# First attention of a two-layer transformer: its loop written out, four buffers for the copied probabilities, and another order on TensorE

## The chip, the cores and the metric

The kernel runs on one core of one Trainium2 chip. The metric is device time in microseconds (us) for the whole program; the value given is the median of three runs. A profile is one more execution, recorded by the hardware profiler.

Engine names in the rows: PE is TensorE (PEld its weight loads), DVE is VectorE, ACT is ScalarE, POOL is GpSimd, SP is SyncE, which here only issues transfers.

## The reference

Two post-norm transformer layers on an input of 4 x 512 x 512 float32. The edited part is the first layer's attention: 32 query heads and 8 key heads of 16 columns, rotary positions, causal. For each query row only the 128 largest scores are kept before the softmax:

```python
draft = einsum('bhqd,bhkd->bhqk', qr, kr) + causal
_, draft_indices = top_k(draft, 128)
mask = full(neg).at[..., draft_indices].set(0.0)       # and causal again
scores = einsum('bhqd,bhkd->bhqk', qr, kr) / sqrt(16) + mask
out = einsum('bhqk,bhkd->bhqd', softmax(scores), v)    # then @ Wo.T
```

A feed-forward layer with 4-bit weights, a windowed attention and a feed-forward layer with four low-rank experts follow; none of them is edited.

## The kernel before, in words

`attend_layer0` (L553) works on 32 groups; a group is one batch entry and one key head with its four query heads (R0 = 4). The 512 query rows of a group are four tiles of 128, and they make three units (KINDS = 3): tiles 0 and 1 together, tile 2, tile 3. Four groups, 12 units, make a turn (UNITS = 12), and there are eight turns.

A unit passes through stages. TensorE computes the scores into PSUM (`scores`, L694, with the causal mask added by L699). VectorE takes each row's largest score and its mean and variance (`statistics`, L766 and L770). ACT computes exponentials (`exponentials`, L965). GpSimd guesses a threshold for each row (`first_guess`, L899 to L912) and corrects it (`correct`, L921 to L930) after each of four counts of the entries above it, which ACT makes (`count_above`, L983). VectorE makes the exact count and finds the bound that keeps 128 (`below`, `select`, L781 to L815), asks TensorE for the number of rows that this did not settle (`sum_unsure`, L743), reads it into a register (`finish`, L846 to L848) and jumps over the code of `select_again` (L820) when it is zero; when it is not, it redoes that head by sixteen rounds of eight maxima. Then the kept probabilities go, chunk by chunk of 128 x 128 for each of the four heads, through three steps: TensorE transposes them (`turn`, L717) into one of two PSUM banks of `ps_t`, ACT copies them to `pT` in SBUF (`probs_out`, L996), and TensorE multiplies them with the values into `ps_o` (`attend`, L735). A unit has three or four chunks (CHUNKS). ACT last copies the product out (`output`, L1004).

The stages of one step belong to different units: a step of unit u runs scores for unit u + 9, exponentials for u + 8, counts for u + 7 to u + 4, exact counts for u + 2, and transposes and products for u. Each engine runs its part in an order that is written by hand, and the engines meet by semaphores alone. TensorE's order in a step, and ACT's:

```python
has(sum_unsure, 1)
has(turn(0), 0); has(turn(1), 0); has(scores, 9)
has(attend(0), 0); has(turn(2), 0); has(attend(1), 0); has(turn(3), 0)
has(attend(2), 0); has(attend(3), 0)
...
has(exponentials, 8); has(probs_out(0), 0); has(probs_out(1), 0)
has(count_above(3), 4); has(probs_out(2), 0); has(count_above(2), 5)
has(probs_out(3), 0); has(count_above(1), 6); has(count_above(0), 7); has(output, 0)
```

(Several lines of the source stand on one here.) `turns` (L646) emits nine steps that fill the pipeline, then a hardware loop (`Fori`) over seven turns whose body is 12 steps, then the last turn's 12 steps. Inside the loop the values that semaphores are waited for are worked out in registers. SP loads the next group's queries and keys in a loop of its own (L673) when the scores of an earlier group are done.

Of the kernel before, what the change touches and what calls it, by code (L numbers as in the profile page):

```python
# [7 lines left out]
ACT = mybir.ActivationFunctionType  # L8
# [8 lines left out]
P = 128  # L17
# [9 lines left out]
HD0 = D // H0  # L27
R0 = H0 // G0
# [33 lines left out]
def after(k, unit=1):  # L62


    return unit * k + START
# [487 lines left out]
def attend_layer0(nc, a, ident, ident16, v_all, q_dram, k_dram, o_all, rsum, first):  # L553
# [5 lines left out]
    KINDS = 3  # L559
    GROUPS = NB * G0  # L560
    IN_TURN = 4
    UNITS = KINDS * IN_TURN
    TURNS = GROUPS // IN_TURN
    SLOTS = UNITS
    KEPT = 2 * KINDS
    ROUNDS = KEEP // TOP
    AHEAD = 9
    PARTS = ([(0, 0), (1, P)], [(2, 0)], [(3, 0)])
    CHUNKS = ([(0, 0), (1, 0), (1, 1)], [(2, kb) for kb in range(3)], [(3, kb) for kb in range(4)])
    PER_GROUP = sum(len(c) for c in CHUNKS)  # L570
    with ExitStack() as ctx:
# [30 lines left out]
        unsure = m.sbuf("unsure", [P, R0 + 1])  # L602
        ones = m.sbuf("ones", [P, 1])
        unsure_int = m.sbuf("unsure_int", [1, R0 + 1], I32)
        pT = m.sbuf("pT", [P, 2, R0 * P])
        ps_s = m.psum("ps_s", [P, R0, S])
        ps_t = m.psum("ps_t", [P, 2, R0 * P])
        ps_o = m.psum("ps_o", [P, 512])
# [18 lines left out]
        pool_passed = m.sem("pool_passed")  # L627
        kept = m.sem("kept")
        turned = m.sems("turned")
        pT_out = m.sems("pT_out")  # L630
        attended = m.sems("attended")
        scaled = m.sem("scaled")

        block = ctx.enter_context(nc.Block())
# [5 lines left out]

        def chunk(ii, u, x):

            local = u // KINDS * PER_GROUP + sum(len(CHUNKS[k]) for k in range(u % KINDS)) + x
            return local % 2, ii * (IN_TURN * PER_GROUP // 2) + local // 2

        def turns(eng, step):  # L646

            def run(ii, u, last):  # L650
                def at(ahead):
                    v = u + ahead
                    if v < 0 or (last and v >= UNITS):
                        return None
                    return (ii + 1, v - UNITS) if v >= UNITS else (ii, v)

                def has(stage, ahead):
                    unit = at(ahead)
                    if unit:
                        stage(*unit)  # L660
                step(has, at, u)

            for u in range(-AHEAD, 0):
                run(0, u, False)
            with eng.Fori(0, TURNS - 1) as ii:
                for u in range(UNITS):
                    run(ii, u, False)
            for u in range(UNITS):
                run(TURNS - 1, u, True)

        @block.sync
        def _(sp):
            with sp.Fori(1, GROUPS // 2) as ii:  # L673
                for s in range(2):

                    sp.wait_ge(scored, ii * (4 * KINDS) + 2 * KINDS * (s - 1))
                    load_heads(sp, q_dram, k_dram, qT, kT, ii * 2 + s, s, heads_in[s])

        @block.tensor
        def _(pe):  # L680
            start_ahead(pe, heads_in, *attended)
            pe.wait_ge(consts_ready, 6 + SLOTS)

            def scores(ii, u):
                g, s, n = u // KINDS, u // KINDS % 2, ii * UNITS + u
                if u % KINDS == 0:
                    pe.wait_ge(heads_in[s], after(ii * (IN_TURN // 2) + g // 2, 16 * HEAD_LOADS))
                for h in range(2):
                    pe.wait_ge(exped, after(n * 2 + h - 1))
                    for j in (2 * h, 2 * h + 1):  # L690
                        rows = slice(j % 2 * (P // 2), (j % 2 + 1) * (P // 2))
                        for qt, col in PARTS[u % KINDS]:
                            L = (qt + 1) * P
                            nc.tensor.matmul(ps_s[:, j, col:col + L], qT[rows, s, j // 2, qt * P:(qt + 1) * P],  # L694
                                             kT[rows, s, 0:L], start=(col == 0), stop=False, skip_group_check=True)
                    for j in (2 * h, 2 * h + 1):
                        for qt, col in PARTS[u % KINDS]:
                            diagonal = slice(col + qt * P, col + (qt + 1) * P)
                            last = nc.tensor.matmul(ps_s[:, j, diagonal], ident16[:], mask[:], start=False, stop=True,  # L699
                                                    skip_group_check=True)  # L700
                    last.then_inc(scored, 1)

            def turn(x):

                def stage(ii, u):
# [3 lines left out]
                    bank, c = chunk(ii, u, x)  # L709

                    rows = exps[u] if qt == 0 else probs[u % KEPT]
                    if x == 0:
                        pe.wait_ge(exped, after(2 * (ii * UNITS + u + 1)))
                        pe.wait_ge(kept, ii * UNITS + u + 1)
                    pe.wait_ge(pT_out[bank], after(c))
                    for j in range(R0):
                        last = nc.tensor.transpose(ps_t[:, bank, j * P:(j + 1) * P],  # L717
                                                   rows[:, j, kb * P:(kb + 1) * P], ident[:])
                    last.then_inc(turned[bank], 1)
                return stage  # L720

            def attend(x):

                def stage(ii, u):
                    chunks, i = CHUNKS[u % KINDS], ii * IN_TURN + u // KINDS
                    if x >= len(chunks):
                        return
                    qt, kb = chunks[x]
                    col = (qt - chunks[0][0]) * R0 * HD0
                    bank, c = chunk(ii, u, x)  # L730
                    if x == 0:
                        pe.wait_ge(scaled, after(ii * UNITS + u))
                    pe.wait_ge(pT_out[bank], after(c + 1))
                    for j in range(R0):
                        last = nc.tensor.matmul(ps_o[:, col + j * HD0:col + (j + 1) * HD0], pT[:, bank, j * P:(j + 1) * P],  # L735
                                                v_all[:, i, kb, :], start=(x == 0 and j == 0),
                                                stop=(kb == qt), skip_group_check=True)
# [20 lines left out]
            turns(pe, step)  # L758

        @block.vector  # L760
        def _(dve):
# [98 lines left out]
                has(statistics, 9)  # L860

            dve.wait_ge(consts_ready, 6 + SLOTS)
            turns(dve, step)

        @block.gpsimd
        def _(pool):
# [80 lines left out]
                move(3, moved_near, at, u % 2)  # L947
                move(1, moved_far, at, u % 2)

            turns(pool, step)  # L950

        @block.scalar
        def _(act):
            start_ahead(act, exped, pT_out, scaled)

            def exponentials(ii, u):
                n, i = ii * UNITS + u, ii * IN_TURN + u // KINDS
# [31 lines left out]
            def probs_out(x):  # L989
                def stage(ii, u):  # L990
                    if x >= len(CHUNKS[u % KINDS]):
                        return
                    bank, c = chunk(ii, u, x)
                    act.wait_ge(turned[bank], c + 1)
                    act.wait_ge(attended[bank], after(c))
                    nc.scalar.activation(pT[:, bank, :], ps_t[:, bank, :], ACT.Copy).then_inc(pT_out[bank], 1)  # L996
                return stage

            def output(ii, u):
                chunks, i = CHUNKS[u % KINDS], ii * IN_TURN + u // KINDS  # L1000
                bank, c = chunk(ii, u, len(chunks) - 1)
# [14 lines left out]
                has(count_above(0), 7)  # L1016
                has(output, 0)

            turns(act, step)

# [1089 lines left out]
```

## Time and profile before

| what | value |
|---|---|
| median of 3 runs | 3564.83 us (3561.39 to 3565.06) |
| profiled execution | 3563.31 us, around a span of 3561.5 us |
| busy over the span | PE 3033.4 us (85%), PEld 2359.9 (66%), DVE 2034.5 (57%), ACT 1801.9 (51%), POOL 1189.6 (33%) |

The shares are means over stages with different limits. First attention lies between about 104 us, its first scores, and 1,545 us, its last output copy, and TensorE's granted clock is far lower there than in the second half. A granted clock of 0.5 is half of full speed. "issue" as a releaser means that the engine waited for nothing that the profile shows. An ACTIVATE with an accumulated result is followed by a short ACTIVATION_READ_ACCUMULATOR.

### The profile page before, as it was taken

The page shows a single profiled execution, that of the slowest core. Times are in us where ns is not written, and L with a number is a line of the kernel's source. Part 1 is how long each engine was busy: PE and PEld are TensorE (multiplying, and loading weights), DVE is VectorE, ACT ScalarE, POOL GpSimd, SP SyncE. Part 2 cuts the span into 40 slices and gives each one's busy share as a digit, 9 for nine tenths or more (in the row PEclk, how much of TensorE's full clock was granted, in tenths as well). Part 3 has the DMA queues.
Part 4 walks back from the last instruction along what each step waited for, and adds up shares of the span by engine and source line. Part 5 has one row for each costly group of instructions (what it writes and reads, how often), then busy time and mean ns, then how long its engine had stood idle before and what let it go on. Part 6 is the DMA issues. An engine that isn't in the chain of part 4 may idle for free. (4 is left out here: it accounts for less than half of the span.)

```text
span 3561.5 us, 49097 instructions
## 1 busy us (share of the span) xinstructions
PE 3033.4 (85%) x13997; PEld 2359.9 (66%) x13997; DVE 2034.5 (57%) x4778; ACT 1801.9 (51%) x4816; POOL 1189.6 (33%) x3421
## 2 busy tenths in 40 slices
PE   7277777777777767778999998999999999999989
PEld 6166666666666656754444445888888888888864
DVE  7498888888888889876111112443433433433435
ACT  3799999999999979811100002232332332232221
POOL 3677777777777757501000000100100110010000
PEclk9555555555555555557999999999999999999989
DMA  5100000000000000012000000000000000000001
GB/s 172 55 26 21 19 19 19 19 18 19 19 19 19 19 18 10 1 68 79 9 0 0 0 0 36 18 30 0 29 12 18 12 18 29 12 18 12 1 16 48
DMA packets 41417, 85.05 MB, mean 24 GB/s; under 512 B 11508, under 2 KB 11768, under 8 KB 38640
## 3 DMA queue, kind: packets, MB, share of 16 engines
q1 hardware_dynamic: 41204, 83.05, 7.2%
q14 instruction: 182, 1.49, 0.1%
q8 instruction: 31, 0.51, 0.1%
HBM read 68.32 MB, written 14.68 MB: 23 GB/s over the span
## 5 line engine op out<-in xcount | busy, mean ns | idle before, releaser
L983 ACT ACTIVATE a_junk_act<-a_exps,a_thr 128x256 bf16<-128x256 f32 (+2 forms) x1536 | 922.8, 612 | 1.1 <-POOL a_thr L930 1.1
L735 PEld LDWEIGHTS a_ps_o<-v_all,a_pT 128*128 128x128 f32 x2560 | 573.3, 333 | 14.4 <-ACT x_all L1004 7.6
L735 PE MATMUL a_ps_o<-v_all,a_pT 128*128 (+1 forms) x2560 | 561.4, 366 | 11.4 <-ACT a_pT L996 11.4
L1601 POOL TENSOR_TENSOR a_probs<-a_probs,a_rinv 128x1024 f32<-128x1024 f32 x64 | 121.4, 1898 | 1117.8 <-DVE a_rinv L1627 1117.8
L694 PE MATMUL a_ps_s<-a_kT,a_qT 64*128 64x384 f32 (+3 forms) x512 | 146.0, 616 | 385.1 <-ACT a_exps L965 363.6
L694 PEld LDWEIGHTS a_ps_s<-a_kT,a_qT 64*128 64x128 f32 x512 | 69.2, 296 | 443.4 <-ACT a_exps L965 404.3
L1424 PE MATMUL a_ps_p<-a_xT_high,a_w_low 128*128 128x512 f32 (+1 forms) x768 | 316.9, 413 | 6.9 <-DVE a_w_low L1612 6.9
L1540 ACT ACTIVATE a_probs<-a_probs 128x1024 f32<-128x1024 f32 x64 | 67.8, 1060 | 497.6 <-DVE a_probs L1620 497.6
L983 ACT ACTIVATION_READ_ACCUMULATOR a_junk_act<-a_exps,a_thr 128x1 f32 x1536 | 306.1, 199 | 0.0
L1653 DVE TENSOR_TENSOR x_all<-a_ps_y,x_all 128x512 f32<-128x512 f32 (+1 forms) x128 | 88.5, 692 | 380.0 <-PE a_ps_y L1506 380.0
L1427 PE MATMUL a_ps_p<-a_xT_high,a_w_high 128*128 128x512 f32 (+1 forms) x768 | 301.3, 392 | 0.0
L1425 PE MATMUL a_ps_p<-a_xT_low,a_w_high 128*128 128x512 f32 (+1 forms) x768 | 300.4, 391 | 0.0
L717 PE MATMUL a_ps_t<-ident_sb,a_probs 128*128 128x128 f32 x1152 | 300.1, 428 | 0.0
L965 ACT ACTIVATE a_exps<-a_ps_s,a_nmax 128x128 f32<-128x128 f32 (+3 forms) x512 | 234.1, 524 | 44.5 <-DVE a_stats L770 39.5
L766 DVE TENSOR_REDUCE a_nmax<-a_ps_s 128x4 f32<-128x512 f32 (+3 forms) x128 | 187.7, 1488 | 103.2 <-PE a_ps_s L699 102.9
L717 PEld LDWEIGHTS a_ps_t<-ident_sb,a_probs 128*128 128x128 f32 x1152 | 244.2, 243 | 2.5
L1632 DVE TENSOR_TENSOR a_oT_low<-a_ps,a_oT_high 128x512 fp32r<-128x512 f32 x128 | 82.5, 686 | 267.2 <-ACT a_oT_high L1550 267.2
L996 ACT ACTIVATE a_pT<-a_ps_t 128x512 f32<-128x512 f32 x320 | 180.3, 598 | 72.9 <-PE a_ps_t L717 72.8
L815 DVE SCALAR_TENSOR_TENSOR a_probs<-a_exps,a_bound 128x384 f32<-128x384 f32 (+2 forms) x384 | 214.9, 616 | 0.0
L786 DVE SCALAR_TENSOR_TENSOR a_probs<-a_exps,a_thr 128x384 f32<-128x384 f32 (+2 forms) x384 | 211.7, 616 | 0.0
L781 DVE TENSOR_SCALAR_CACHE_REDUCE a_junk<-a_exps,a_thr 128x384 uint8<-128x384 f32 (+2 forms) x384 | 211.0, 608 | 0.0
L1502 PE MATMUL a_ps_y<-a_wo_high,a_oT_low 128*128 128x512 f32 x512 | 199.9, 390 | 2.5 <-DVE a_oT_low L1632 2.5
(219 smaller groups left out, 6121.3 us busy)
## 6 DMA issues: line engine op xcount, KB each, us to landing
a_qT<-q_scratch SPq DMA_DIRECT2D x256, 64.0 KB, 1.9
a_loaded<-in_w1T SPq DMA_DIRECT2D x8, 1536.0 KB, 6.3
a_kT<-k_scratch SPq DMA_DIRECT2D x256, 32.0 KB, 1.7
a_loaded<-in_wo1T SPq DMA_DIRECT2D x8, 1024.0 KB, 4.8
xT_all<-in_qw_gu SPq DMA_DIRECT2D x4, 1376.0 KB, 5.7
p_xT<-in_xT SPq DMA_DIRECT2D x16, 256.0 KB, 6.3
q_scratch<-p_high SPq DMA_DIRECT2D x16, 256.0 KB
q_scratch<-p_low SPq DMA_DIRECT2D x16, 256.0 KB
```

Of the source, the lines that this page charges most:

```text
L694: nc.tensor.matmul(ps_s[:, j, col:col + L], qT[rows, s, j // 2, qt * P:(qt + 1) * P], kT[rows, s, 0:L], start=(col == 0), stop=False, skip ...
L717: last = nc.tensor.transpose(ps_t[:, bank, j * P:(j + 1) * P], rows[:, j, kb * P:(kb + 1) * P], ident[:])
L735: last = nc.tensor.matmul(ps_o[:, col + j * HD0:col + (j + 1) * HD0], pT[:, bank, j * P:(j + 1) * P], v_all[:, i, kb, :], start=(x == 0 an ...
L781: last = nc.vector.tensor_scalar(junk[:, j, 0:L], exps[u][:, j, col:col + L], thr[:, u, j:j + 1], None, ALU.is_ge, ALU.add, accum_out=exac ...
L786: last = nc.vector.scalar_tensor_tensor(out=probs[u % KEPT][:, j, :], in0=row, scalar=thr[:, u, j:j + 1], in1=row, op0=ALU.is_lt, op1=ALU. ...
L815: last = nc.vector.scalar_tensor_tensor(out=probs[u % KEPT][:, j, :], in0=row, scalar=bound[:, j, 1:2], in1=row, op0=ALU.is_gt, op1=ALU.mu ...
L965: last = nc.scalar.activation(exps[u][:, j, col:col + L], ps_s[:, j, col:col + L], ACT.Exp, bias=nmax[:, u, x, j:j + 1], **sums)
L983: last = nc.scalar.activation(junk_act[:, c, j, 0:L], exps[u][:, j, col:col + L], ACT.Sign, bias=thr[:, u, j:j + 1], scale=-1.0, accum_out ...
L1424: nc.tensor.matmul(ps_p[:, n % 2, :], w_low[:, k, cols], xT_high[:, k, b, :], start=(k == 0), stop=False)
L1425: nc.tensor.matmul(ps_p[:, n % 2, :], w_high[:, k, cols], xT_low[:, k, b, :], start=False, stop=False)
L1427: last = nc.tensor.matmul(ps_p[:, n % 2, :], w_high[:, k, cols], xT_high[:, k, b, :], start=False, stop=(k == KC - 1))
L1502: nc.tensor.matmul(ps_y[:, t % 2, :], oT_low[:, j, rows], wo_high[:, j, :], start=(j == 0), stop=False)
```

## The change

The number of buffers in `pT` goes from two to four, and chunk n of the whole stage uses buffer n % 4. The pairs of semaphores `pT_out` and `attended`, one for each PSUM bank, become one each, counted over all chunks. On TensorE the transposes of chunk 2 stand ahead of the products of chunk 0, and those of chunk 3 ahead of the products of chunk 1. `turns` no longer emits a hardware loop: all 96 steps, and the nine ahead of them, are written out on each engine, and SP's loop over groups too, so that every wait is for a constant.

```diff
+    PT = 4
-        pT = m.sbuf("pT", [P, 2, R0 * P])
+        pT = m.sbuf("pT", [P, PT, R0 * P])
-        pT_out = m.sems("pT_out")
-        attended = m.sems("attended")
+        pT_out = m.sem("pT_out")
+        attended = m.sem("attended")
...
-            local = u // KINDS * PER_GROUP + sum(len(CHUNKS[k]) for k in range(u % KINDS)) + x
-            return local % 2, ii * (IN_TURN * PER_GROUP // 2) + local // 2
+            n = ii * IN_TURN * PER_GROUP + u // KINDS * PER_GROUP + sum(len(CHUNKS[k]) for k in range(u % KINDS)) + x
+            return n, n % 2, n // 2
...
-            for u in range(-AHEAD, 0):
-                run(0, u, False)
-            with eng.Fori(0, TURNS - 1) as ii:
-                for u in range(UNITS):
-                    run(ii, u, False)
-            for u in range(UNITS):
-                run(TURNS - 1, u, True)
+            for n in range(-AHEAD, TURNS * UNITS + behind):
                 def has(stage, ahead):
-                    unit = at(ahead)
+                    unit = at(n + ahead)
                     if unit:
                         stage(*unit)
-                step(has, at, u)
+                step(has, lambda ahead: at(n + ahead), n % UNITS)
...
-            with sp.Fori(1, GROUPS // 2) as ii:
-                for s in range(2):
-                    sp.wait_ge(scored, ii * (4 * KINDS) + 2 * KINDS * (s - 1))
-                    load_heads(sp, q_dram, k_dram, qT, kT, ii * 2 + s, s, heads_in[s])
+            for i in range(2, GROUPS):
+                sp.wait_ge(scored, 2 * KINDS * (i - 1))
+                load_heads(sp, q_dram, k_dram, qT, kT, i, i % 2, heads_in[i % 2])
...
-                    pe.wait_ge(pT_out[bank], after(c))
+                    if n >= 2:
+                        pe.wait_ge(pT_out, n - 1)
...
-                    pe.wait_ge(pT_out[bank], after(c + 1))
+                    pe.wait_ge(pT_out, n + 1)
-                    last.then_inc(attended[bank], 1)
+                    last.then_inc(attended, 1)
...
                 has(scores, 9)
+                has(turn(2), 0)
                 has(attend(0), 0)
-                has(turn(2), 0)
+                has(turn(3), 0)
                 has(attend(1), 0)
-                has(turn(3), 0)
                 has(attend(2), 0)
                 has(attend(3), 0)
...
-                    act.wait_ge(attended[bank], after(c))
-                    nc.scalar.activation(pT[:, bank, :], ps_t[:, bank, :], ACT.Copy).then_inc(pT_out[bank], 1)
+                    if n >= PT:
+                        act.wait_ge(attended, n - PT + 1)
+                    nc.scalar.activation(pT[:, n % PT, :], ps_t[:, bank, :], ACT.Copy).then_inc(pT_out, 1)
...
-                act.wait_ge(attended[bank], after(c + 1))
+                act.wait_ge(attended, n + 1)
```

## Rows read from the trace of the kernel before

**Rows 1.** The page: busy tenths in 40 slices of the span, ACT and granted clock.
```profile
ACT  3799999999999979811100002232332332232221
...
PEclk9555555555555555557999999999999999999989
```

**Rows 2.** Windows: from:to, length, then each engine's busy us, clock, DMA share, GB/s.
```profile
418.00:590.00 172.00, 130.12 (x630) 114.13 (x628) 150.04 (x445) 163.60 (x513) 126.51 (x407) 0.50 0.07 19
...
1520.00:1545.00 25.00, 24.96 (x119) 23.89 (x117) 8.40 (x25) 6.47 (x12) 0.00 (x0) 0.50 0.00 1
```

**Rows 3.** Waits from 418 to 590 us, by engine: us in total, times, longest us.
```profile
ACT a_pT L996 <- PE a_ps_t L717: 7.4, 8, 1.1
ACT a_exps L965 <- issue: 1.0, 1, 1.0
...
DVE a_nmax L766 <- PE a_ps_s L699: 10.5, 7, 3.3
DVE a_missing L795 <- DVE a_unsure_int L846: 7.1, 9, 0.8
DVE a_missing L795 <- issue: 3.3, 3, 1.1
...
PE a_ps_s L694 <- ACT a_exps L965: 37.8, 16, 4.3
...
POOL a_error L921 <- ACT a_junk_act L983: 23.8, 24, 1.8
```

**Rows 4.** Timeline of ACT in two units: start, us, line, operation [idle before <-releaser].
```profile
604.83 1.07 ACT L996 ACTIVATE a_pT<-a_ps_t 128x512 f32<-128x512 f32 x2
...
607.65 0.21 ACT L983 ACTIVATION_READ_ACCUMULATOR a_junk_act<-a_exps,a_thr 128x1 f32 x1
608.91 0.60 ACT L996 ACTIVATE a_pT<-a_ps_t 128x512 f32<-128x512 f32 x1 [1.04 <-PE a_ps_t L717]
...
611.79 0.58 ACT L996 ACTIVATE a_pT<-a_ps_t 128x512 f32<-128x512 f32 x1
...
617.06 0.21 ACT L1004 ACTIVATE x_all<-a_ps_o 128x64 f32 x1
...
622.69 0.22 ACT L983 ACTIVATION_READ_ACCUMULATOR a_junk_act<-a_exps,a_thr 128x1 f32 x1
623.75 0.60 ACT L996 ACTIVATE a_pT<-a_ps_t 128x512 f32<-128x512 f32 x1 [0.85 <-PE a_ps_t L717]
```

**Rows 5.** Timeline of PE in the same two units, and at the drain.
```profile
606.02 1.84 PE L735 MATMUL a_ps_o<-v_all,a_pT 128*128 x8
607.70 1.09 PE L717 MATMUL a_ps_t<-ident_sb,a_probs 128*128 128x128 f32 x4
...
614.40 0.20 PE L743 MATMUL a_ps_f<-a_unsure,a_ones 128*1 128x5 f32 x2
...
620.87 1.83 PE L735 MATMUL a_ps_o<-v_all,a_pT 128*128 x8
622.54 1.09 PE L717 MATMUL a_ps_t<-ident_sb,a_probs 128*128 128x128 f32 x4
...
1482.88 1.86 PE L735 MATMUL a_ps_o<-v_all,a_pT 128*128 128x16 f32 x8 [3.50 <-ACT a_pT L996]
```

**Rows 6.** Waits of ACT from 113 to 1,460 us.
```profile
ACT a_pT L996 <- PE a_ps_t L717: 53.9, 58, 1.1
...
ACT a_exps L965 <- issue: 5.0, 6, 1.0
```

**Rows 7.** Timeline of ACT around the head that is redone.
```profile
1284.02 2.42 ACT L965 ACTIVATE a_exps<-a_ps_s,a_nmax 128x512 f32<-128x512 f32 x4 [18.72 <-DVE a_stats L770]
...
1290.63 0.60 ACT L996 ACTIVATE a_pT<-a_ps_t 128x512 f32<-128x512 f32 x1 [0.83 <-PE a_ps_t L717]
...
1299.50 0.37 ACT L965 ACTIVATE a_exps<-a_ps_s,a_nmax 128x128 f32<-128x128 f32 x1 [0.95 <-DVE a_stats L770]
```

**Rows 8.** Timeline of DVE behind the head that is redone.
```profile
1275.75 0.17 DVE L795 TENSOR_SCALAR a_missing<-a_exact 128x4 f32<-128x4 f32 x1 [3.18 <-issue]
```

More of the change, by code:

```diff
@@ L641, in chunk, with turns, at @@
         def chunk(ii, u, x):
-            local = u // KINDS * PER_GROUP + sum(len(CHUNKS[k]) for k in range(u % KINDS)) + x
-            return local % 2, ii * (IN_TURN * PER_GROUP // 2) + local // 2
[L646 to L655, printed above, removed]
+            n = ii * IN_TURN * PER_GROUP + u // KINDS * PER_GROUP + sum(len(CHUNKS[k]) for k in range(u % KINDS)) + x
+            return n, n % 2, n // 2
+        def turns(step, behind=0):
+            def at(n):
+                return (n // UNITS, n % UNITS) if 0 <= n < TURNS * UNITS else None
+            for n in range(-AHEAD, TURNS * UNITS + behind):
                 def has(stage, ahead):
-                    unit = at(ahead)
+                    unit = at(n + ahead)
                     if unit:
                         stage(*unit)
-                step(has, at, u)
-            for u in range(-AHEAD, 0):
-                run(0, u, False)
-            with eng.Fori(0, TURNS - 1) as ii:
-                for u in range(UNITS):
-                    run(ii, u, False)
-            for u in range(UNITS):
-                run(TURNS - 1, u, True)
+                step(has, lambda ahead: at(n + ahead), n % UNITS)
         @block.sync
         def _(sp):
-            with sp.Fori(1, GROUPS // 2) as ii:
-                for s in range(2):
-                    sp.wait_ge(scored, ii * (4 * KINDS) + 2 * KINDS * (s - 1))
-                    load_heads(sp, q_dram, k_dram, qT, kT, ii * 2 + s, s, heads_in[s])
+            for i in range(2, GROUPS):
+                sp.wait_ge(scored, 2 * KINDS * (i - 1))
+                load_heads(sp, q_dram, k_dram, qT, kT, i, i % 2, heads_in[i % 2])
         @block.tensor
         def _(pe):
-            start_ahead(pe, heads_in, *attended)
+            start_ahead(pe, heads_in)
             pe.wait_ge(consts_ready, 6 + SLOTS)
@@ L708, in stage @@
                     qt, kb = CHUNKS[u % KINDS][x]
-                    bank, c = chunk(ii, u, x)
+                    n, bank, c = chunk(ii, u, x)
                     rows = exps[u] if qt == 0 else probs[u % KEPT]
@@ L729, in stage @@
                     col = (qt - chunks[0][0]) * R0 * HD0
-                    bank, c = chunk(ii, u, x)
+                    n, _, _ = chunk(ii, u, x)
                     if x == 0:
                         pe.wait_ge(scaled, after(ii * UNITS + u))
-                    pe.wait_ge(pT_out[bank], after(c + 1))
+                    pe.wait_ge(pT_out, n + 1)
                     for j in range(R0):
-                        last = nc.tensor.matmul(ps_o[:, col + j * HD0:col + (j + 1) * HD0], pT[:, bank, j * P:(j + 1) * P],
+                        last = nc.tensor.matmul(ps_o[:, col + j * HD0:col + (j + 1) * HD0], pT[:, n % PT, j * P:(j + 1) * P],
                                                 v_all[:, i, kb, :], start=(x == 0 and j == 0),
                                                 stop=(kb == qt), skip_group_check=True)
-                    last.then_inc(attended[bank], 1)
+                    last.then_inc(attended, 1)
                 return stage
@@ L750, in step @@
                 has(scores, 9)
+                has(turn(2), 0)
                 has(attend(0), 0)
-                has(turn(2), 0)
+                has(turn(3), 0)
                 has(attend(1), 0)
-                has(turn(3), 0)
                 has(attend(2), 0)
                 has(attend(3), 0)
-            turns(pe, step)
+            turns(step)
         @block.vector
@@ L862, in _ @@
             dve.wait_ge(consts_ready, 6 + SLOTS)
-            turns(dve, step)
+            turns(step)
         @block.gpsimd
@@ L948, in step @@
                 move(1, moved_far, at, u % 2)
-            turns(pool, step)
+            turns(step)
         @block.scalar
         def _(act):
-            start_ahead(act, exped, pT_out, scaled)
+            start_ahead(act, exped, scaled)
             def exponentials(ii, u):
@@ L992, in stage @@
                         return
-                    bank, c = chunk(ii, u, x)
+                    n, bank, c = chunk(ii, u, x)
                     act.wait_ge(turned[bank], c + 1)
-                    act.wait_ge(attended[bank], after(c))
-                    nc.scalar.activation(pT[:, bank, :], ps_t[:, bank, :], ACT.Copy).then_inc(pT_out[bank], 1)
+                    if n >= PT:
+                        act.wait_ge(attended, n - PT + 1)
+                    nc.scalar.activation(pT[:, n % PT, :], ps_t[:, bank, :], ACT.Copy).then_inc(pT_out, 1)
                 return stage
@@ L1000, in output @@
                 chunks, i = CHUNKS[u % KINDS], ii * IN_TURN + u // KINDS
-                bank, c = chunk(ii, u, len(chunks) - 1)
-                act.wait_ge(attended[bank], after(c + 1))
+                n, _, _ = chunk(ii, u, len(chunks) - 1)
+                act.wait_ge(attended, n + 1)
                 first, last = chunks[0][0], chunks[-1][0]
@@ L1017, in step @@
                 has(output, 0)
-            turns(act, step)
+            turns(step)
 class Norm:
```

## The prediction

> **What bounds the kernel now.** The page's slices come first: they show where the changed code runs. Each slice is 3561.5 / 40 = 89 us. ACT is busy for 0.9 or more in all slices from the third to the sixteenth but one, from 178 us to about 1,425, and TensorE's granted clock stands at 0.5 there, the lower of its two levels [rows 1]. That is the first attention; nothing outside it is edited. Next, the busy times of one stretch of 172 us inside it, beside the waits of the same stretch [rows 2, 3]. Its length is one turn of the loop (12 units, four groups of heads), to within 1 us. ACT is busy for 163.60 us of 172, and its named waits are 7.4 + 1.0 us: together 172.0, so ACT has no other gap. The other engines wait for ACT: TensorE 37.8 us for the exponentials (L965), GpSimd 23.8 us for the counts (L983). VectorE waits 10.5 us for scores, which themselves wait for ACT's exponentials, so all else it does, small pauses included, fills at most 172 - 10.5 = 161.5 us. The order of the engines by work per turn is therefore ACT 163.6, VectorE 161.5, TensorE at most 172 - 37.8 = 134.2. What a shorter ACT turn is worth ends at VectorE's 161.5, and the reader should keep that 2.1 us margin in mind.
>
> Then ACT's own timeline, to see what the 7.4 us are [rows 4]. In a unit with four chunks ACT copies chunks 0 and 1 (604.83), counts four rows of 256 (done at 607.65 + 0.21 = 607.86), and then sits 1.04 us until chunk 2 is transposed. In the next unit the same wait is 0.85 us. In the third, whose count is over 512 columns, there is none: eight waits in twelve units. TensorE's timeline says why the chunk is late [rows 5]: after the scores it does the products of chunk 0 (606.02), and only then, at 607.70, the transposes of chunk 2; ACT starts its copy 608.91 - 607.70 = 1.21 us after they start. The other unit has the same distance, 623.75 - 622.54 = 1.21.
>
> **The change, part by part.** *The order on TensorE.* The transposes of chunk 2 move ahead of the products of chunk 0, so they can start at 606.02 in place of 607.70, if their wait is met: it asks that chunk 0 was copied (the PSUM bank is the same), which ended about 605.4, in the middle of the pair of copies at 604.83. The products that start at 606.02 now wait for that same copy. Then chunk 2 is ready for ACT at 606.02 + 1.21 = 607.23, and ACT comes for it at 607.86: 0.63 to spare, and the 1.04 goes. In the next unit 620.87 + 1.21 = 622.08 against 622.69 + 0.22 = 622.91: 0.83 to spare, and the 0.85 goes.
>
> What is late next? Chunk 3 now follows the products of chunk 0: at the long durations of the rows 606.02 + 1.09 + 1.84 + 1.21 = 610.16, and ACT, 1.04 earlier than at 611.79, asks for it at 610.75: 0.59 to spare. The products of chunk 0 are 1.09 later, but what TensorE does after the scores stays the same work and ends where it did, at 614.40; ACT's output copy (L1004), which needs the last product, moves from 617.06 to 616.02 and has 1.4 us left after the last short matmul. No other queue is passed: no DMA moves, and the head loads on SP wait for the same scores as before.
>
> *Four buffers of copied probabilities.* Without them the early transposes would not help: with two, the copy of chunk 2 must wait for the products of chunk 0, now behind those transposes. With four it waits for chunk n - 4, products of the unit before, over long since. No instruction is added; I cost it at nothing, and it is part of what the order gains. The joint semaphores count the same events in an order that each issuing engine already keeps: nothing.
>
> *The loop written out.* ACT pauses once per turn at its exponentials with nothing that released it, 1.0 us in this stretch; six such pauses in the stage make 5.0 us [rows 6]. They recur at the distance of a turn, so I take them for the jump back, and they go. Waits on constants need no register arithmetic; ACT shows no gap left that it could shorten: nothing. The price of reading about three times as much code (105 unit steps written out in place of 9 + 12 + 12 = 33) is not in the trace. Its lower bound is nothing: the last turn is written out already, and ACT shows no pause of that kind in it. Its upper bound is the worst pause after a jump (below). I take nothing.
>
> *The sum.* From the start to 1,460 us ACT waits 53.9 us for transposes and 5.0 us at the turns [rows 6]. Two of the 58 waits will give nothing: where VectorE redoes one head, ACT stands 18.72 us for statistics and 0.95 us in the next unit, and the chunk waits just ahead of these (the 1.04 kind and the 0.83) only lengthen them [rows 7]. So 53.9 - 1.04 - 0.83 + 5.0 = 57.0 us. Behind 1,482.88 TensorE runs almost without a break (24.96 busy of the last 25 us), where the new order issues the same work: no gain; its clock stays at 0.50 even there [rows 2, 5]. The profiled execution took 3563.31 us around a span of 3561.5, and becomes 3506.3; it lies 1.5 under the median of the runs, so the forecast for the median is 3564.83 - 57.0 = 3507.8, about 3508.
>
> **Does VectorE allow it?** A turn shrinks to 163.6 us, VectorE needs at most 161.5: it waits 2.1 us a turn in place of 10.5. Behind the redone head it has no lead and regains only 0.5 us per group; a further loss of 1 or 2 us there is in the range, not in the sum.
>
> **The rivals.** *VectorE becomes the bound (13 in 100).* Per unit it pauses 0.79 us between the flag it reads and the next instruction (9 in the stretch), and 1.1 us in three others [rows 3]. Were all twelve 1.1, its turn would be 161.5 + 9 x 0.31 = 164.3, 0.7 above ACT's, 6 us in eight turns: 3514. If closer overlap slowed it by 2% (3.2 us), 1.1 us a turn, 9 us: 3517; a few times that reaches 3535. For it: the margin is 1.3%. Against: waiting less for scores adds no work.
>
> *The wait moves (5 in 100).* A spare of 0.59 to 0.83 us could prove too short, if a transpose ahead of products takes longer than one behind them; half of the gain at the chunks would be left: 3508 + 26 = 3534. Against: the distance of 1.21 is the same in both kinds of unit.
>
> *No change that can be told (4 in 100).* The pipeline could be held by a ring through VectorE and TensorE, ACT being only full along with it: 3565. Against: both wait for ACT in every group.
>
> *Slower (4 in 100): code that is jumped over.* Every written-out unit carries the code for redoing a head, which VectorE jumps over when nothing is flagged. After the one redo its next instruction came 3.18 us late [rows 8] in place of 0.79. If the jump cost that in every unit, VectorE's turn would be 161.5 + 12 x 2.4 = 190 us, 18 more than now, 8 x 18 = 144: about 3709. It decides from about 0.9 us more per unit (172 - 161.5 = 10.5 over twelve). Against: the loop's body already holds the same code twelve times, and there the jump costs 0.79, or 1.1 in a quarter of the units; the distance jumped does not change. The Trainium skill, Runtime: NRT & Kernel Launch, section Instruction fetch mechanics, says that code is fetched ahead in sequence only and that a taken jump out of the fetched window waits for a fetch. By that rule this rival is real wherever the target lies outside, and the turn's jump back always pays; the trace agrees with the second part (1.0 us on ACT) and shows the first only as the 0.3 us in a quarter of the units.
>
> **How the numbers follow.** The likeliest case (74 in 100) is 57 us less, between 3502 (every listed wait goes, and a microsecond or two more at the drain) and 3514. The range of eight in ten reaches down to 3500 and up to 3525, over most of the first rival. A measurement of this kernel tells about 0.2% (7 us) from no change. Faster by more: 0.74 + 0.13 + 0.05 = 0.92, and I say 0.91; within 0.2%: 0.04; slower: 0.05.
>
> **What would show it.** In the changed profile ACT should wait almost nowhere for transposes before its last exponentials, ACT's pauses at each turn's distance should be gone, and a group should take about 41.0 us in place of 43.0. VectorE's waits for scores should shrink from 10.5 to about 2 us a turn, and the stop of 18.7 us at the redone head should stay, about 1 us longer. The prediction is wrong if ACT's gaps reappear ahead of its exponentials (VectorE the bound), ahead of chunk 3 or the output (the wait moved), or if VectorE's pause behind the flag grows.

## The result: 1.8% faster, a little more than the range allowed

The changed kernel takes 3497.43 us (median of 4 runs, 3495.39 to 3499.87), the kernel before 3563.36 us on the same chip (median of 4, 3561.39 to 3565.06). The ratio is 0.9816, with a 95% interval from 0.9803 to 0.9828. The gain is 65.9 us, where 57.0 were forecast, and the median lies 2.6 us below the low end of the range. The profiled execution took 3499.87 us around a span of 3498.1; against the profiled execution before, 3563.31, that is 63.4 us.

The page of the changed kernel, its slices of ACT and the granted clock, beside [rows 1]:

```profile
ACT  3799999999999899502000003222222322332221
...
PEclk9555555555555555559999999999999999999989
```

ACT's full stretch ends about two thirds of a slice sooner (a slice is 87 us now), and everything behind it looks as it did. The next view is the windows over one turn's worth of work inside that stretch, which is now 164 us where [rows 2] had 172; the columns are those of [rows 2].

```profile
418.00:582.00 164.00, 130.85 (x632) 114.68 (x632) 151.10 (x450) 164.00 (x521) 127.65 (x408) 0.50 0.08 20
```

ACT is busy for all of it. The waits of the same stretch, beside [rows 3], and then those of ACT alone from 100 to 1,400 us, beside [rows 6]:

```profile
PE a_ps_s L680 <- ACT a_exps L952: 32.7, 16, 3.7
POOL a_error L908 <- ACT a_junk_act L970: 16.1, 15, 1.5
DVE a_missing L782 <- DVE a_unsure_int L833: 8.5, 11, 0.8
...
DVE a_nmax L753 <- PE a_ps_s L685: 2.0, 7, 0.4
DVE a_missing L782 <- issue: 1.1, 1, 1.1
```

```profile
ACT a_exps L952 <- DVE a_stats L757: 41.4, 5, 19.8
```

The reader should see three things. In the stretch ACT has no wait at all; up to 1,400 us the waits for transposes and the six pauses at the turns are gone (of the 58 waits in [rows 6], 57 lie there and one at the start of the drain, defined below), and only the waits for statistics are left. VectorE's wait for scores fell from 10.5 us to 2.0, the margin that the prediction worked out as 2.1. And VectorE's pause behind the flag is as it was, 0.8 us, or 1.1 now and then: jumping over the redone code costs no more when it is written out.

ACT's timeline in one unit with four chunks, the kind at 604.83 in [rows 4]: start, duration, line, operation.

```profile
622.21 2.67 ACT L952 ACTIVATE a_exps<-a_ps_s,a_nmax 128x384 f32<-128x384 f32 x4
624.07 1.78 ACT L984 ACTIVATE a_pT<-a_ps_t 128x512 f32<-128x512 f32 x2
...
626.50 1.22 ACT L970 ACTIVATE a_junk_act<-a_exps,a_thr 128x256 bf16<-128x256 f32 x1
626.90 0.91 ACT L970 ACTIVATION_READ_ACCUMULATOR a_junk_act<-a_exps,a_thr 128x1 f32 x1
627.07 1.22 ACT L984 ACTIVATE a_pT<-a_ps_t 128x512 f32<-128x512 f32 x1
...
629.96 1.21 ACT L984 ACTIVATE a_pT<-a_ps_t 128x512 f32<-128x512 f32 x1
...
635.22 0.84 ACT L992 ACTIVATE x_all<-a_ps_o 128x64 f32<-128x64 f32 x1
```

And TensorE's in the same unit, beside [rows 5]:

```profile
625.97 1.06 PE L704 MATMUL a_ps_t<-ident_sb,a_probs 128*128 128x128 f32 x4
626.83 1.73 PE L722 MATMUL a_ps_o<-v_all,a_pT 128*128 128x16 f32 x8
628.39 1.09 PE L704 MATMUL a_ps_t<-ident_sb,a_probs 128*128 128x128 f32 x4
629.28 5.14 PE L722 MATMUL a_ps_o<-v_all,a_pT 128*128 128x16 f32 x24
634.35 0.20 PE L730 MATMUL a_ps_f<-a_unsure,a_ones 128*1 128x5 f32 x2
```

The transposes of chunk 2 (625.97) now stand ahead of the products of chunk 0 (626.83), and ACT goes from its count at 626.90 to the copy at 627.07. The output copy comes at 635.22, 0.87 us behind the start of the last short matmul, and waits for nothing.

For the sizes below I use three distances of each profile: a **group** (from one group's first 384-column exponentials to the next group's), the **stage** (the first group's such start to the last group's) and the **drain** (from there to the last output copy). Before, they are 42.97 us (43.75 to 44.05 where a turn ends), 1327.36 and 102.18; after, 40.79 to 40.89, 1264.34 and 101.11. So 63.0 us came from the stage and 1.1 from the drain; the stage began 0.6 later. One group stands apart: that of the head that is redone takes 62.91 us before and 63.45 after.

### The profile page after: what moved, and what is told of

It is laid out like the page before. It is cut to its first block and busy times, and to the rows that moved or that the text cites. A ratio compares the mean times of both kernels' runs of the same rounds, so it can differ in the third digit from the quotient of the medians.

```text
span 3498.1 us, 46478 instructions
## 1 busy us (share of the span) xinstructions
PE 3026.2 (87%) x13965; PEld 2355.9 (67%) x13997; DVE 2030.6 (58%) x4778; ACT 1795.2 (51%) x4816; POOL 1179.0 (34%) x3421
## 5 line engine op out<-in xcount | busy, mean ns | idle before, releaser
L970 ACT ACTIVATE a_junk_act<-a_exps,a_thr 128x256 bf16<-128x256 f32 (+2 forms) x1536 | 1016.5, 1097 | 1.7 <-POOL a_thr L917 1.7
L970 ACT ACTIVATION_READ_ACCUMULATOR a_junk_act<-a_exps,a_thr 128x1 f32 x1536 | 831.7, 684 | 0.0
L722 PEld LDWEIGHTS a_ps_o<-v_all,a_pT 128*128 128x128 f32 x2560 | 557.0, 331 | 1.3 <-ACT a_pT L984 1.3
L722 PE MATMUL a_ps_o<-v_all,a_pT 128*128 128x16 f32 x2560 | 544.1, 365 | 1.2 <-ACT a_pT L984 1.2
L952 ACT ACTIVATE a_exps<-a_ps_s,a_nmax 128x128 f32<-128x128 f32 (+3 forms) x512 | 278.9, 995 | 41.4 <-DVE a_stats L757 41.4
L984 ACT ACTIVATE a_pT<-a_ps_t 128x512 f32<-128x512 f32 x320 | 287.0, 1075 | 15.8 <-PE a_ps_t L704 15.8
L704 PEld LDWEIGHTS a_ps_t<-ident_sb,a_probs 128*128 128x128 f32 x1152 | 229.9, 230 | 14.1 <-ACT a_pT L984 11.6
```

Of the source, the lines that this page charges most:

```text
L952: last = nc.scalar.activation(exps[u][:, j, col:col + L], ps_s[:, j, col:col + L], ACT.Exp, bias=nmax[:, u, x, j:j + 1], **sums)
L970: last = nc.scalar.activation(junk_act[:, c, j, 0:L], exps[u][:, j, col:col + L], ACT.Sign, bias=thr[:, u, j:j + 1], scale=-1.0, accum_out ...
L984: nc.scalar.activation(pT[:, n % PT, :], ps_t[:, bank, :], ACT.Copy).then_inc(pT_out, 1)
```

## The experiments

Three questions: what is the order worth by itself and the loop by itself; are four buffers needed; and how near is VectorE. Three more runs, at the end, are about the drain. The kernel before took 3564.1 us (median of 13 runs) on each of the two chips of the first eight, 3564.82 (9 runs) on that of the last three. Stage and drain are those of one profiled execution each.

| kernel | median (range), us | ratio to before (interval) | group | stage | drain |
|---|---|---|---|---|---|
| 1 new order, loops kept | 3508.56 (3506.96–3509.0) | 0.9842 (0.9829–0.9856) | 40.79, turn ends 43.5 | 1278.33 | 98.30 |
| 2 written out, old order | 3555.56 (3554.25–3556.92) | 0.9976 (0.9966–0.9985) | 42.93 | 1320.61 | 102.33 |
| 3 change, two buffers | 3548.52 (3546.67–3549.68) | 0.9956 (0.9941–0.9972) | 42.67 | 1313.66 | 98.97 |
| 4 change, three buffers | 3496.37 (3493.67–3499.05) | 0.9811 (0.9796–0.9826) | 40.77–40.87 | 1263.68 | 98.60 |
| 5 order, only ACT written out | 3494.46 (3493.54–3496.26) | 0.9805 (0.9789–0.9822) | 40.77–40.87 | 1263.74 | 98.45 |
| 6 order, only ACT's and SP's loop kept | 3512.03 (3510.74–3512.83) | 0.9852 (0.9836–0.9869) | 40.79, turn ends 43.5 | 1278.47 | 101.10 |
| 7 change, more work on VectorE | 3531.9 (3529.91–3535.59) | 0.991 (0.9894–0.9927) | 41.6–42.0 | 1296.02 | 102.22 |
| 8 before, the same work on VectorE | 3566.55 (3565.21–3569.22) | 1.0006 (0.9996–1.0015) | 42.98, turn ends 43.8–44.3 | 1330.04 | 103.48 |
| 9 change, old order in the last nine units | 3499.93 (3497.94–3500.8) | 0.982 (0.9803–0.9836) | 40.79–40.92 | 1264.46 | 101.59 |
| 10 old order, new in the last nine units | 3553.31 (3551.88–3556.72) | 0.9969 (0.9957–0.9982) | 42.93 | 1320.85 | 101.86 |
| 11 the change again | 3497.18 (3494.96–3499.47) | 0.981 (0.9794–0.9827) | 40.79–40.90 | 1264.45 | 101.11 |

### 1. The order and four buffers, loops kept

```diff
--- before
+    PT = 4
-        pT = m.sbuf("pT", [P, 2, R0 * P])
+        pT = m.sbuf("pT", [P, PT, R0 * P])
-            return local % 2, ii * (IN_TURN * PER_GROUP // 2) + local // 2
+            return local % 2, ii * (IN_TURN * PER_GROUP // 2) + local // 2, local % PT
...
-                has(attend(0), 0)
                 has(turn(2), 0)
-                has(attend(1), 0)
+                has(attend(0), 0)
                 has(turn(3), 0)
+                has(attend(1), 0)
...
-                    act.wait_ge(attended[bank], after(c))
-                    nc.scalar.activation(pT[:, bank, :], ps_t[:, bank, :], ACT.Copy).then_inc(pT_out[bank], 1)
+                    act.wait_ge(attended[bank], after(c - 1))
+                    nc.scalar.activation(pT[:, buf, :], ps_t[:, bank, :], ACT.Copy).then_inc(pT_out[bank], 1)
```

> The hardware loops stay; only the order on TensorE and the four buffers change. Theory A (a pause that goes gives its listed idle time and about 0.1 us more, because ACT's next instruction otherwise starts about 0.1 us before the recorded end of the one ahead): a group inside a turn takes 40.8 to 40.9 us as in the changed kernel, the group at a turn's end about 0.95 longer, so 6 x 0.95 = 6 us more than the changed kernel: about 3503. Theory B (the gain beyond the listed idle time comes from the written-out code, register arithmetic that ACT no longer does): a group takes 42.97 - 1.88 = 41.1 us and the time is about 3511.

3508.56 us, a gain of 55.5. Within a turn the group is 40.79 us, as in the change, so the order does all of it there, and no part of the gain comes from waits on constants. But the turn ends did not behave. ACT's waits over the stage, and its timeline at one turn end:

```profile
ACT a_exps L966 <- issue: 12.4, 12, 1.3
```

```profile
344.54 0.63 ACT L984 ACTIVATION_READ_ACCUMULATOR a_junk_act<-a_exps,a_thr 128x1 f32 x1
344.63 1.02 ACT L997 ACTIVATE a_pT<-a_ps_t 128x512 f32<-128x512 f32 x1
...
349.90 0.65 ACT L1005 ACTIVATE x_all<-a_ps_o 128x64 f32 x1
351.72 1.27 ACT L966 ACTIVATE a_exps<-a_ps_s,a_nmax 128x512 f32<-128x512 f32 x2 [1.17 <-issue]
353.73 1.27 ACT L966 ACTIVATE a_exps<-a_ps_s,a_nmax 128x512 f32<-128x512 f32 x2 [0.74 <-issue]
```

The kernel before at the same place:

```profile
357.30 0.21 ACT L1004 ACTIVATE x_all<-a_ps_o 128x64 f32 x1
357.49 1.26 ACT L965 ACTIVATE a_exps<-a_ps_s,a_nmax 128x512 f32<-128x512 f32 x2
359.50 1.26 ACT L965 ACTIVATE a_exps<-a_ps_s,a_nmax 128x512 f32<-128x512 f32 x2 [0.75 <-issue]
```

Before, ACT paused once at a turn, in the middle of its exponentials. Now it pauses there and ahead of them as well: twelve pauses, 12.4 us, in place of six and 5.0. Theory A had put a turn end at 0.95 us; its time is 5.6 us too low. The turn's last group is 43.39 to 43.57 us, 2.6 to 2.8 longer than the others; before it was 0.8 to 1.1 longer.

### 2. Written out, old order and two buffers

```diff
--- after
-    PT = 4
+    PT = 2
...
-                has(turn(2), 0)
                 has(attend(0), 0)
-                has(turn(3), 0)
+                has(turn(2), 0)
                 has(attend(1), 0)
+                has(turn(3), 0)
```

> Only the loops are written out; two buffers and the old order on TensorE. Theory A: a group takes 42.97 us everywhere, and only the six longer groups (0.86 to 1.07 each) shrink: 5.8 us less than before, about 3557.5. Theory B: every group is some 0.2 us shorter as well, 42.75, and the time is about 3551.

3555.56 us, a gain of 8.5, two more than theory A's 3557.5 allowed. ACT's waits for transposes are all there and the pauses at the turns are not:

```profile
ACT a_pT L984 <- PE a_ps_t L704: 52.6, 58, 1.0
```

The stage is 6.75 us shorter than before. Of the 8.5 in the median the other 2 are not settled by the profile: its drain is 102.33, as before, and its execution was the slowest of nine, 6.4 us below the profiled execution before.

### 3 and 4. Two and three buffers

```diff
--- after
-    PT = 4
+    PT = 2      # kernel 3
+    PT = 3      # kernel 4
```

> Written out and with the new order, but with two buffers. My step says that the buffers are what lets the order work: the copy of chunk 2 must wait for the products of chunk 0, now behind the transposes of chunk 2, and so starts 606.02 + 0.89 + 1.73 + about 0.2 = 608.84, where it started at 608.91 before: ACT waits again, and the time is that of the written-out loop alone, 3555 to 3560. The rival (two buffers are enough, the order alone does it): 3497.

> Written out and with the new order, with three buffers. The copy of chunk n then waits for products n - 3. By the times of the changed kernel chunk 3 needs the products of chunk 0, done some 2 us ahead of it, and chunk 2 those of the unit before: no new wait, 3497 as with four. If a third buffer is not enough, chunk 3 waits in every third unit, and a group takes over 41 us.

With two buffers 3548.52 us: nearly all of the order's gain is gone, and the wait is where the prediction put it, on the products:

```profile
ACT a_pT L984 <- PE a_ps_o L722: 45.4, 58, 0.8
```

I had expected 3555 to 3560; at 0.8 us the wait is somewhat shorter than the one it replaces, so 7 us more were left. With three buffers the result is that of four.

### 5 and 6. Whose loop it is

Kernel 5 is kernel 1 with ACT's turns alone written out. Kernel 6 writes out TensorE's, VectorE's and GpSimd's and keeps ACT's.

```diff
--- kernel 1
-        def turns(eng, step):
+        def turns(eng, step, written=False):
...
+            if written:
+                for ii in range(TURNS - 1):
+                    for u in range(UNITS):
+                        run(ii, u, False)
+            else:
+                with eng.Fori(0, TURNS - 1) as ii:
+                    for u in range(UNITS):
+                        run(ii, u, False)
...
-            turns(act, step)
+            turns(act, step, True)       # kernel 5; kernel 6: for pe, dve and pool instead
```

> New order and four buffers; only ACT's loop is written out, the other engines keep theirs. Theory C (the 2.6 to 2.7 us that the groups at a turn's end take longer with the loops kept are ACT's own jump back): every group takes 40.8 to 40.9 us and the time is that of the changed kernel, 3497 to 3500. Theory D (it is the jump of another engine, which ACT feels as a late result, or the loads that SP issues): those groups stay some 2 us longer, and the time is about 3508.

> The reverse: new order, four buffers, all engines' steps written out but ACT's (SP keeps its own loop too). Theory C: six groups of 43.4 to 43.6 us and about 3508, as with all loops kept. Theory D: groups of 40.8 to 40.9 us throughout and 3497.

Kernel 5 is as fast as the change, even below the 3497 to 3500 expected, and ACT has no pause at a turn. Kernel 6 keeps them all, at 3512.03 us where about 3508 was expected; its stage is that of kernel 1, its drain 2.8 us longer:

```profile
ACT a_exps L971 <- issue: 12.6, 12, 1.4
```

So the pauses are ACT's own jump back, and the loops of the other engines cost nothing that can be told.

### 7 and 8. How near VectorE is

One more operation on VectorE in each unit, into a tile that nobody reads. It is extra work; the outputs are the same.

```diff
--- after (kernel 7), before (kernel 8)
+        pad = m.sbuf("pad", [P, S])
...
+                row = exps[u][:, 0, col:col + L]
+                nc.vector.scalar_tensor_tensor(out=pad[:, 0:L], in0=row, scalar=thr[:, u, 0:1], in1=row,
+                                               op0=ALU.is_lt, op1=ALU.mult)
```

> The changed kernel with one more instruction per unit on VectorE (a masked multiply of one row into a tile that nothing reads; 0.40, 0.53 or 0.66 us by the unit's width, 6.4 us in a turn). If ACT leaves VectorE only the 2.0 us a turn that its waits for scores show, a turn grows by about 4.4 us and the time by some 33 us: about 3530. If VectorE is not the next bound: 3497.

> The same instruction added to the kernel before, where VectorE waits 10.5 us a turn: hidden, 3564, give or take the microsecond that the stop at the redone head may grow by. If VectorE shared the bound with ACT already, the time grows by 6.4 us a turn, some 50 us.

In the change it costs 34.5 us, and ACT now waits for VectorE's statistics 32 times, where the change has 5:

```profile
ACT a_exps L956 <- DVE a_stats L758: 70.1, 32, 25.0
```

Four groups take 167.1 to 167.6 us there (the first four 41.62 + 41.95 + 42.00 + 42.00), 3.6 to 4.1 more than the change's 163.5, where 4.4 were expected; VectorE, which waited 2.0 us in the change, waits for no scores there. Not all of the 34.5 is this: the redone head's group alone is 68.55 us long in place of 63.45. In the kernel before the same work is hidden (1.0006, an interval that holds 1): VectorE's waits for scores shrink from [rows 3]'s 10.5 us to

```profile
DVE a_nmax L767 <- PE a_ps_s L700: 4.3, 4, 2.0
```

The same addition is free in the one kernel and costs 1% in the other. That is the margin of 10.5 and of 2.0 us a turn.

### 9, 10 and 11. The drain

The drains in the table did not fit the prediction: with the new order (kernels 1 and 3 to 6, and the change) they scatter from 98.3 to 101.1 us, with the old one (before, kernel 2) they are 102.2 and 102.3. Kernels 7 and 8, with more work on VectorE, are left aside here. The changed kernel's windows show where its granted clock left 0.50, and TensorE's timeline what followed:

```profile
1440.00:1445.00 5.00, 3.79 (x18) 3.68 (x18) 4.90 (x23) 3.21 (x9) 1.69 (x8) 0.50 0.00 0
...
1455.00:1460.00 5.00, 3.14 (x26) 3.04 (x24) 4.22 (x13) 0.94 (x3) 0.00 (x0) 0.84 0.00 0
1460.00:1465.00 5.00, 1.61 (x9) 1.57 (x10) 4.90 (x16) 0.33 (x1) 0.00 (x0) 0.50 0.00 0
```

```profile
1463.39 0.19 PE L730 MATMUL a_ps_f<-a_unsure,a_ones 128*1 128x5 f32 x2 [5.25 <-DVE a_unsure L797]
```

```diff
--- after
+                if at(9) is None:            # kernel 9; kernel 10: is not None
+                    has(attend(0), 0)
+                    has(turn(2), 0)
+                    has(attend(1), 0)
+                    has(turn(3), 0)
+                else:
                     has(turn(2), 0)
                     has(attend(0), 0)
                     has(turn(3), 0)
                     has(attend(1), 0)
```

> The change, but in the last nine units, where no scores are left, TensorE keeps the old order. Question: from the last 384-column exponentials to the last output the kernel before took 102.2 us, with a granted clock of 0.50 throughout, and the kernels with the new order took 98.3 to 101.1 us, with a clock above 0.5 in pieces. Theory A (the new order within those last units makes the pieces with the higher clock): the drain goes back to about 102.2 us at 0.50, and the median is 1 to 3 us above the change's. Theory B (what ran ahead decides, or chance): 98 to 101 us with clocks above 0.5, and the change's time.

> The change, with four buffers and all written out, but the old order up to the last nine units and the new order only there. Theory A (the order in the last units): the drain is 98 to 101 us with a clock above 0.5 in pieces, and the median 1 to 4 us below the 3555.6 of the kernel that only writes out, some of it from three or so pauses of 1 us that the last units hold. Theory B: about 102.2 us at 0.50, and 3555 or so; four buffers with the old order gain nothing.

> The change itself once more, for the scatter of its drain. If the length of the drain belongs to the execution and not to the kernel, it differs from the 101.1 us of the first profile by a microsecond or more, and by two or three if the clock's pieces fall elsewhere; if it belongs to the kernel, 101.1 again. Median 3497.

The change run again has the same windows, and all of its drain, at 0.50:

```profile
1455.00:1460.00 5.00, 5.00 (x26) 4.69 (x26) 4.22 (x11) 2.02 (x4) 0.00 (x0) 0.50 0.00 0
1460.00:1465.00 5.00, 5.00 (x26) 4.86 (x26) 4.90 (x15) 0.72 (x2) 0.00 (x0) 0.50 0.00 0
```

Yet its drain is 101.11 us, as in the first profile. So the same kernel can have the higher clock in one execution and not in another, and in the first profile it bought nothing: TensorE ran ahead and stood 5.25 us until VectorE's sums came. Where a piece at a higher clock comes late in the drain (windows of 5 us at 0.82 from 1,464 us in kernel 4, 0.81 at the same place in kernel 5, 0.78 from 1,479 us in kernel 1, 0.75 from 1,513 us in kernel 3), the drain is 98.3 to 99.0.

Kernels 9 and 10 stood at 0.50 through the drain too, with 101.59 and 101.86 us. So at 0.50 the drain is 102.2 to 102.3 with the old order throughout, 101.6 to 101.9 with either mixture, and 101.1 with the new one: the order saves 1.1 us there at most. The medians go the way of theory A (kernel 9 is 2.75 us above kernel 11, kernel 10 is 2.2 below kernel 2), but the ranges overlap, and kernel 10's profile, with the new order in the last units and the clock at 0.50, is what A said would not be. No profile with the old order in the last units shows the higher clock, and some with the new order do. That the order makes it more likely would fit both; with one profile of each kernel it stays open.

## Why the gain was larger than predicted

**Right, step by step.** ACT bounds the stage, and takes its shorter turn in full. The new order removes both kinds of wait, in all 58 places, and the spare at chunk 3 and at the output held. Four buffers cost nothing, and without more than two the order is worth little (kernel 3); that three would do (kernel 4) was not considered. At the redone head the two waits that go do lengthen the stop, as forecast: its listed idle time grows by 19.85 + 1.84 - 18.72 - 0.95 = 2.02 us [rows 7], where 1.87 were deducted. The group grows by 0.5 us besides (62.91 to 63.45), inside the 1 or 2 us that the prediction left to the range:

```profile
1228.27 2.42 ACT L952 ACTIVATE a_exps<-a_ps_s,a_nmax 128x512 f32<-128x512 f32 x4 [19.85 <-DVE a_stats L757]
...
1243.70 0.37 ACT L952 ACTIVATE a_exps<-a_ps_s,a_nmax 128x128 f32<-128x128 f32 x1 [1.84 <-DVE a_stats L757]
```

VectorE did not become the bound: 2.0 us a turn are left, and kernel 7 shows what comes with less. No wait moved elsewhere. And the code that is jumped over did not slow VectorE. The Trainium skill, Runtime: NRT & Kernel Launch, section Instruction fetch mechanics, says that code in sequence is fetched ahead, the cost mostly hidden, and that a taken jump out of the fetched window waits. The first half agrees with kernel 2 (no pause of that kind on ACT in three times the code), the second with ACT's jump back, below.

**Mis-sized: the chunk waits.** The sum took each wait at its listed idle time, 52.0 us for the 56 that count; 55 of them, 51.0 us, lie in the stage and one in the drain. From kernel 2 to the change, the same written-out code in the two orders, the stage shrinks by 1320.61 - 1264.34 = 56.3 us. The listed idle time of a wait runs from the recorded end of the instruction before. But ACT without a wait does not start its next instruction at that end: in kernel 1 the copy starts at 344.63, 0.09 us behind the *start* of the read ahead of it, and well before that read's recorded end. In [rows 4] the distance from start to start is 608.91 - 607.65 = 1.26 and 623.75 - 622.69 = 1.06. The waits there cost 1.17 and 0.97 us, where 1.04 and 0.85 were listed: 0.12 to 0.13 more for each. A group bears this out: 42.97 - 40.79 = 2.18 us with the loops kept, against 1.04 + 0.85 = 1.89 listed; 0.25 of the 0.29 are this, the rest is spread over other starts in hundredths. In the change some of it is given back, since from about the tenth group to the redone head a group takes 40.88 in place of 40.79: the copy at 627.07 starts 0.17 us behind the read's start at 626.90, not 0.09. The chunk is 0.08 late there, so the forecast spare of 0.63 is used up. Added up by groups, from kernel 2 to the change: six lose 2.13 us each, eighteen 2.04 or 2.05, the three behind the redone head 2.14, the third group, which has one wait, 1.07, and the redone head's group grows by 0.74 (62.71 to 63.45): 12.8 + 36.8 + 6.4 + 1.1 - 0.7 = 56.4, against the 56.3 measured.

**Mis-sized: the loops.** Forecast 5.0 us, the listed pauses. In the old order they are worth 6.75 in the stage (kernel 2), since the turn's last group is 0.8 to 1.1 us longer than the others, and every group loses 0.04 when written out (42.97 to 42.93). More was hidden: with the new order the same loops cost 1278.33 - 1264.34 = 14.0 us of the stage (kernel 1 to the change), 11 in the median. The traces show where it was hidden. ACT's sequencer (`ACTq`), which takes instructions ahead of the engine, jumps back as soon as TensorE's last products of the turn let the output copy go; what it does next is the arithmetic at the loop's head. At the first turn end, before and then in kernel 1:

```profile
L665 ACTq COMPARE_BRANCH  x1: 50/50/50, 354.9 to 354.9; - x1
L665 ACTq FUSED_REGOPS  x1: 74/74/74, 357.4 to 357.4; - x1
...
L666 ACTq COMPARE_BRANCH  x1: 50/50/50, 349.1 to 349.1; - x1
L666 ACTq FUSED_REGOPS  x1: 74/74/74, 351.6 to 351.6; - x1
```

From the jump to that arithmetic 2.4 to 2.7 us pass at each of the six turn ends, in both kernels, and about 1 us behind each jump the profile has a packet of the instruction queue. Before, the engine still has counts to do, and its output copy starts 2.4 us behind the jump (357.30), so the wait is covered. In the new order ACT is no longer held up by chunks and starts that copy 0.8 to 0.9 us behind the jump (349.90); the rest shows, ahead of the exponentials. A second packet follows 0.5 to 0.8 us behind the first exponentials, and ACT's pause in their middle shows in both. So the prediction's 5.0 us were the second wait alone; the first was paid beneath ACT's own work, and taking the chunk waits away uncovers it, as kernel 1 shows. The change escapes this because it writes the loop out.

**Wrong: "no gain; its clock stays at 0.50 even there".** The drain is 1.1 us shorter at 0.50. About 0.5 of that belongs to the last nine units, for which no gain was forecast (102.33 - 101.86 from kernel 2 to kernel 10, 101.59 - 101.11 from kernel 9 to the change); the rest fits the one chunk wait of the sum that lies there, 0.97 us listed. And in some executions the clock rises in the drain, which is then up to 2.8 us shorter still (kernel 1).

The profiles add up: the stage gave 1327.36 - 1264.34 = 63.0 us and the drain 1.1, less 0.6 for the later start: 63.5, as the profiles say (63.4). The median gained 2.5 more, 65.9, since the profiled execution of the change was its slowest of four (3499.87; the fastest took 3495.39). What the faster ones did otherwise no profile of the change shows. Those of kernels 4 and 5, 6.2 and 6.3 us below it, show what can differ: 0.7 or 0.6 us lie in the stage, 2.5 or 2.7 in the drain, and 2.5 or 2.8 behind the last output copy, in code that is the same in all three. There the granted clock goes from 0.50 to 1.00 about 94 us behind that copy, in the change about 97. So a part of the 2.5 may have nothing to do with the change.

So the sum should have read: chunk waits 56.3, loops 6.75, drain 1.1, less 0.6 for the start, 63.5 in place of 57.0 between the two profiles, with 2.5 more in the median that stay open. The likeliest case was the right one. Its two large terms were priced from below, the chunk waits because a pause was read as its listed idle time, the loops because the listed pauses were not all that they cost; a forecast of 63.5 would have been 3501.

**A better version?** Kernels 4 and 5 lie 1 to 3 us below the change, with intervals that overlap its own (0.9796–0.9826 and 0.9789–0.9822 against 0.9803–0.9828, and 0.9794–0.9827 in the repeat). They are as fast with less: three buffers, or one engine's loop written out in place of all. None is shown to be faster.

## What to carry to other kernels

Price a pause on a busy engine from start to start, against a place where the same two instructions follow each other without one; its listed idle time understates it, here by 0.12 to 0.13 us in waits listed at 0.85 and 1.04. A jump back at a loop's end can lie hidden beneath work that the engine has queued; look at the sequencer's rows before you price it, for it shows once the engine has no waits left. Here writing out that engine's loop alone was enough. Before adding or removing anything, subtract the next engine's work from the bound's: here VectorE went from 10.5 us of room in a turn to 2.0, and an addition that was free became 1%.

## What the runs showed of the hardware that was not expected

ACT's recorded durations stretch when it has no pause at all. The page's row for the counts reads 612 ns before and 1,097 now for the same instructions:

```profile
L970 ACT ACTIVATE a_junk_act<-a_exps,a_thr 128x256 bf16<-128x256 f32 (+2 forms) x1536 | 1016.5, 1097 | 1.7 <-POOL a_thr L917 1.7
```

Their pace did not change: counts over 256 columns start every 0.49 us in both kernels, though each is recorded as 1.22 us long at 626.50 and as 0.52 at the same place before. Starts run ahead of the recorded ends by 0.7 us more there, until a stop resets them: right behind the redone head the pair of copies takes 1.10 us (1.07 in [rows 4]), where the pair at 624.07 takes 1.78. Rows of such an engine overlap: the counts' row above and that of the reads behind them (831.7 us) together exceed the 1795.2 us that ACT is busy in the whole program, so for its pace only starts can be compared. Engines that wait for ACT's ends are released later by this lag. TensorE's scores, which wait for the exponentials, start 1.08 us behind a group's first exponentials before (604.05) and 1.79 us behind them in the change (624.00); right behind the redone head it is 1.12 again. The transposes of chunk 2 follow the scores, and this used up the 0.63 us of spare.
